# Graph layers: edge keys and values projected beside the neighbour sum, then gathered as one row an edge

### What is the reference?

```python
def L1(features, W, b, src, dst):               # features: h = relu(layernorm(x))
    total = sum(features, axis=0)
    neigh_sum = segment_sum(features[src], dst)
    h_NN = total - neigh_sum
    return h_NN / max(norm(h_NN), 1e-12) @ W.T + b

def L3(q_nodes, k_edges, v_edges, dst):         # dst is src of the graph here
    q = (q_nodes @ Wq.T + bq).reshape(n, 8, 16)
    k = (k_edges @ Wk.T + bk).reshape(e, 8, 16) # k_edges = edge_attr_128, 206250 x 128
    v = (v_edges @ Wv.T + bv).reshape(e, 8, 16) # v_edges = edge_attr_128_n2
    score = einsum("ehd,ehd->eh", q[dst], k) / 4
    ex = exp(score - segment_max(score, dst)[dst])
    w = ex / segment_sum(ex, dst)[dst]
    return segment_sum(v * w, dst) @ Wo.T + bo
```

### What does the change do?

`sum_edges` also takes the edge rows in their given order, 512 edges (a chunk) beside each of the first 403 groups: SyncE loads the key and value rows, TensorE transposes and projects them, ScalarE copies them, and one row of 264 numbers an edge (128 keys, then eight heads of 16 values and a one) is stored to a table in memory. The index list of a group is written three groups ahead instead of four. `attention_edges` gathers one row an edge from that table into four buffers and has no transposes or projections of edge rows; VectorE reads keys and values from the gathered row. The diff is cut to its core:

```diff
+KVW = D + D + 8
+NKV = -(-E // GE)
+KVP = NKV // U
+KVX = NKV - KVP * U
+
+
+def sum_edges(nc, const, tag, slots, group_block, table, acc, keys, values, wk, wv, kv):
+
 
...
+        raw = sb("raw", [P, 2, 2, G, D])
+        turned = sb("turned", [P, 2, G * P])
+        both = sb("both", [P, 2, G, KVW])
         sum_ps = pb("sum_ps", [P, U, 512])
+        turn_ps = pb("turn_ps", [P, 2, 512])
+        proj_ps = pb("proj_ps", [P, 2, 512])
...
+        def chunk_rows(k, last):
+
+            return slice(E - GE, E) if last else bass.ds(k * GE, GE)
+
+        def chunks_loop(engine, body):
+
+            for r in range(U):
+                body(r, r, True, False, True, False)
+            with engine.Fori(1, KVP) as i:
+                for r in range(U):
+                    body(i * U + r, r, False, False, True, False)
+            with engine.Fori(KVP, NG // U - 1) as i:
+                for r in range(U):
+                    body(i * U + r, r, False, False, False, False)
+            for r in range(U):
+                body(NG - U + r, r, False, True, r < KVX, r == KVX - 1)
+
+        def chunk_of(k, r, last):
+            return KVP * U + r if last else k
 
...
+                def load(c, r, tail):
+                    if not (isinstance(c, int) and c < 2):
+                        sp.wait_ge(s_turn, c * 2 - 2)
+                    for t, a in ((0, keys), (1, values)):
+                        sp.dma_start(raw[:, r % 2, t, :, :], a[chunk_rows(c, tail), :].rearrange("(p j) d -> p j d", j=G)
+                                     ).then_inc(s_raw[r % 2], 16)
+
+                def store(c, r, tail):
+                    sp.wait_ge(s_taken, c * 2 + 2)
+                    if tail:
+
+                        for n in range(2):
+                            sp.wait_ge(s_both[n], 16 * ((c + 1 - n) // 2))
+                    sp.dma_start(kv[chunk_rows(c, tail), :].rearrange("(p j) d -> p j d", j=G), both[:, r % 2, :, :]
+                                 ).then_inc(s_both[r % 2], 16)
+
+                load(0, 0, False)
+                for r in range(U):
+                    load(r + 1, (r + 1) % U, False)
+                    store(r, r, False)
...
+                def turned_copy(c, r):
+                    for t in range(2):
+                        act.wait_ge(s_turn, c * 2 + (t + 1))
+                        nc.scalar.copy(turned[:, t, :], turn_ps[:, t, :]).then_inc(s_turned, 1)
+
+                def take(c, r):
+                    act.wait_ge(s_proj, c * 2 + 1)
+                    if not (isinstance(c, int) and c < 2):
+                        act.wait_ge(s_both[r % 2], (c - r) * (16 // 2) + (r // 2) * 16)
+                    nc.scalar.copy(both[:, r % 2, :, 0:D], proj_ps[:, 0, :].rearrange("p (j d) -> p j d", j=G)).then_inc(s_taken, 1)
+                    act.wait_ge(s_proj, c * 2 + 2)
+                    nc.scalar.copy(both[:, r % 2, :, D:KVW].rearrange("p j (h c) -> p j h c", h=8)[:, :, :, 0:16],
+                                   proj_ps[:, 1, :].rearrange("p (j h c) -> p j h c", j=G, h=8)).then_inc(s_taken, 1)
+
+                def index(k, r):
                     nc.scalar.copy(idx[:, r, :], slot[:, bass.ds(k * G, G), 1]).then_inc(s_idx, 1)
-                groups_loop(act, index)
+
+                def group(k, r, first, last, chunk, tail):
+
+                    if not (first and r == 0) and not (last and r + U - 1 >= U):
+                        act.wait_ge(s_rows[(r + U - 1) % U], (k - r) * (16 * G // U) + (16 * G if r else 0))
+                        index(k + (U - 1), (r + U - 1) % U)
+                    if chunk:
+                        turned_copy(chunk_of(k, r, last), r)
+                        take(chunk_of(k, r, last), r)
+                for r in range(U):
+                    index(r, r)
+                chunks_loop(act, group)
 
...
+                def turn(c, r):
+                    for t in range(2):
+                        if t == 0:
+                            pe.wait_ge(s_raw[r % 2], (c - r) * (32 // 2) + (r // 2 + 1) * 32)
+                        if not (isinstance(c, int) and c == 0):
+                            pe.wait_ge(s_turned, c * 2 + (t - 1))
+                        for j in range(G):
+                            mm = pe.transpose(turn_ps[:, t, j * P:(j + 1) * P], raw[:, r % 2, t, j, :], const["ident"][:, :])
+                        mm.then_inc(s_turn, 1)
+
+                def project(c, r):
+                    for t, w in ((0, wk), (1, wv)):
+                        pe.wait_ge(s_turned, c * 2 + (t + 1))
+                        if not (isinstance(c, int) and c == 0):
+                            pe.wait_ge(s_taken, c * 2 + (t - 1))
+                        for j in range(G):
+                            mm = pe.matmul(proj_ps[:, t, j * D:(j + 1) * D], turned[:, t, j * P:(j + 1) * P], w[:, :],
+                                           start=True, stop=True)
+                        mm.then_inc(s_proj, 1)
+
+                def add_up(k, r, first):
...
+                def group(k, r, first, last, chunk, tail):
+                    if chunk:
+                        turn(chunk_of(k, r, last), r)
+                    add_up(k, r, first)
+                    if chunk:
+                        project(chunk_of(k, r, last), r)
+                chunks_loop(pe, group)
 
...
-def attention_edges(nc, const, tag, slots, group_block, keys, values, wk, wv, queries, shift, acc):
+def attention_edges(nc, const, tag, slots, group_block, kv, queries, shift, acc):
 
...
-        krow = sb("krow", [P, 2, G, D])
-        vrow = sb("vrow", [P, 2, G, D])
+        rows = sb("rows", [P, U, G, KVW])
...
-                    if not (first and r < 2):
-                        pool.wait_ge(s_row_ps, k * 2 - 2)
+                    if not first:
+                        pool.wait_ge(s_msg, k + (1 - U))
                     pool.sem_inc(s_past, 1)
-                    for t, ring, s in ((keys, krow, s_krow), (values, vrow, s_vrow)):
-                        for j in range(G):
-                            nc.gpsimd.indirect_dma_start(
-                                ring[:, r % 2, j, :], None, t[:, :],
-                                bass.IndirectOffsetOnAxis(ap=idx[:, r, j:j + 1], axis=0)).then_inc(s[r % 2], 16)
+                    for j in range(G):
+                        nc.gpsimd.indirect_dma_start(
+                            rows[:, r, j, :], None, kv[:, :],
+                            bass.IndirectOffsetOnAxis(ap=idx[:, r, j:j + 1], axis=0)).then_inc(s_rows[r], 16)
...
                 def group(k, r, first, last):
+                    act.wait_ge(s_z, k + 1)
+                    nc.scalar.activation(w[:, :, :], z[:, :, :], ACT.Exp).then_inc(s_w, 1)
                     if not last:
                         index(k + U, r)
-                    act.wait_ge(s_z, k + 1)
-                    nc.scalar.activation(w[:, :], z[:, :, :].rearrange("p j h -> p (j h)"), ACT.Exp).then_inc(s_w, 1)
                     if not (last and r + 2 >= U):
-                        for step in (key_rows, turned, value_rows, key_copy, value_copy):
-                            step(k + 2, (r + 2) % U)
+                        turned(k + 2, (r + 2) % U)
                     if not (last and r + 1 >= U):
                         rescale(k + 1, (r + 1) % U)
...
                     near, r1 = not (last and r + 1 >= U), (r + 1) % U
                     later, r2 = not (last and r + 2 >= U), (r + 2) % U
-                    between = {0: key_rows, 1: turn, 2: value_rows, 3: project_keys, 5: ask}
+                    between = {1: turn, 5: ask}
                     for h in range(H3):
                         if near:
                             spread(k + 1, r1, h)
@@ -1438,12 +1489,10 @@
                             between[h](k + 2, r2)
                         if h == 4:
                             add_up(k, r)
-                    if later:
-                        project_values(k + 2, r2)
                     if near:
                         look_up(k + 1, r1)
...
                 def products(k, r):
                     dve.wait_ge(s_query_ps, k + 1)
-                    dve.wait_ge(s_key, k + 1)
-                    nc.vector.tensor_tensor(prod[:, :], query_ps[:, :], key[:, :], ALU.mult).then_inc(s_prod, 1)
+                    dve.wait_ge(s_rows[r], (k - r) * (16 * G // U) + 16 * G)
+                    nc.vector.tensor_tensor(prod[:, :].rearrange("p (j d) -> p j d", j=G), query_ps[:, :].rearrange("p (j d) -> p j d", j=G),
+                                            rows[:, r, :, 0:D], ALU.mult).then_inc(s_prod, 1)
 
...
                 def messages(k, r):
-                    dve.wait_ge(s_value, k + 1)
                     dve.wait_ge(s_w, k + 1)
-                    nc.vector.tensor_tensor(msg[:, :, :], value[:, r % 2, :, :],
-                                            w[:, :].unsqueeze(2).to_broadcast([P, G * H3, HC3 + 1]), ALU.mult).then_inc(s_msg, 1)
```

(106 more changed lines are left out.)

### Where does the old version spend its time?

How to read it: one execution, slowest core, us unless ns; L and a number is a source line. 1 busy time by engine, 2 the same in 40 slices (tenths; PEclk the granted TensorE clock), 3 DMA queues, 4 the chain that set the end, 5 groups by cost and what they waited for, 6 DMA issues and landing times. The chain is left out here.

```text
span 22293.3 us, 376543 instructions
## 1 busy us (share of the span) xinstructions
PE 13865.4 (62%) x97116; PEld 12661.5 (57%) x97116; DVE 13158.8 (59%) x44848; ACT 6581.7 (30%) x18377; POOL 13788.2 (62%) x14201
## 2 busy tenths in 40 slices
PE   3222322247777677776444457777678888888887
PEld 1111011137777577775333347777678888888887
DVE  4222422238888588887111138888757777777775
ACT  0000000015555355554000015555423333333332
POOL 4777477746666466664777726666445555555554
PEclk7555555569999788898555558888888888888887
DMA  0000000022222422124211132212321111111113
GB/s 11 2 2 2 11 2 2 2 35 49 48 48 49 42 49 48 48 48 46 51 51 51 51 32 48 47 47 47 35 41 41 41 41 41 41 41 41 41 41 34
DMA packets 565859, 804.95 MB, mean 36 GB/s; under 512 B 354446, under 2 KB 387560, under 8 KB 564708
## 3 DMA queue, kind: packets, MB, share of 16 engines
q0 software_dynamic: 453888, 747.18, 16.1%
q1 hardware_dynamic: 111076, 50.16, 1.8%
HBM read 765.68 MB, written 30.75 MB: 36 GB/s over the span
## 5 line engine op out<-in xcount | busy, mean ns | idle before, releaser
L1490 DVE CUSTOM_DVE_ANT_0 e_junk<-e_spread_ps,e_far 128x512 bf16<-128x512 f32 x3648 | 2476.8, 689 | 1124.9 <-PE e_spread_ps L1412 993.7
L1288 POOL DMA_INDIRECT e_krow<-in_edge_attr,e_idx x1824 | 1772.7, 972 | 2040.0 <-PE e_row_ps L1377 1295.3
L419 POOL DMA_INDIRECT e_rows<-table,e_idx x1824 | 1795.0, 984 | 1298.2 <-issue 549.8
L1412 PE MATMUL e_spread_ps<-ident,e_score 128*128 128x128 f32 x14592 | 2455.1, 302 | 37.8 <-DVE e_gmax L1490 37.7
L419 POOL DMA_INDIRECT e0b_rows<-table,e0b_idx x1824 | 1769.8, 970 | 1136.8 <-issue 535.7
L419 POOL DMA_INDIRECT e0f_rows<-table,e0f_idx x1824 | 1801.7, 988 | 1071.6 <-issue 544.6
L965 POOL DMA_INDIRECT e_rows<-h_rows,e_idx x1824 | 1777.6, 975 | 733.8 <-issue 476.5
L1288 POOL DMA_INDIRECT e_vrow<-in_edge_attr_n,e_idx x1824 | 1722.4, 944 | 555.8 <-issue 490.3
L206 POOL DMA_INDIRECT by_target<-t_send,t_pos x1620 | 1568.2, 968 | 736.4 <-issue 449.7
L206 POOL DMA_INDIRECT by_source<-s_send,s_pos x1620 | 1566.9, 967 | 736.2 <-issue 446.7
L1412 PEld LDWEIGHTS e_spread_ps<-ident,e_score 128*128 128x128 f32 x14592 | 1977.8, 158 | 67.2 <-DVE e_gmax L1490 67.1
(11 more groups left out here) (405 smaller groups left out, 37694.4 us busy)
## 6 DMA issues: line engine op xcount, KB each, us to landing
e0f_rows<-table,e0f_idx POOLq DMA_INDIRECT x1824
e0b_rows<-table,e0b_idx POOLq DMA_INDIRECT x1824
e_rows<-h_rows,e_idx POOLq DMA_INDIRECT x1824
e_rows<-table,e_idx POOLq DMA_INDIRECT x1824
e_krow<-in_edge_attr,e_idx POOLq DMA_INDIRECT x1824
e_vrow<-in_edge_attr_n,e_idx POOLq DMA_INDIRECT x1824
by_target<-t_send,t_pos POOLq DMA_INDIRECT x1620
by_source<-s_send,s_pos POOLq DMA_INDIRECT x1620
```

Source lines behind the costliest of these rows:

```text
L419: nc.gpsimd.indirect_dma_start(rows[:, r, j, :], None, table[:, :], bass.IndirectOffsetOnAxis(ap=idx[:, r, j:j + 1], axis=0)).then_inc(s_r ...
L1288: nc.gpsimd.indirect_dma_start(ring[:, r % 2, j, :], None, t[:, :], bass.IndirectOffsetOnAxis(ap=idx[:, r, j:j + 1], axis=0)).then_inc(s[r ...
L1412: mm = pe.transpose(spread_ps[:, h % 2, j * P:(j + 1) * P], score[:, r % 2, j, h:h + 1].to_broadcast([P, P]), const["ident"][:, :])
L1490: nc.vector.tensor_tensor_reduce(junk[:, h % 2, :], spread_ps[:, h % 2, :], far[:, r % 2, :], 1.0, -2 * FAR, ALU.add, ALU.max, gmax[:, h:h ...
```

### How fast was the old version?

| | |
|---|---|
| time, median of 3 runs | 22313.62 us |
| span of the profiled execution | 22293.3 us |
| PE busy | 13865.4 us (62%) |
| DVE busy | 13158.8 us (59%) |
| POOL busy | 13788.2 us (62%) |
| ACT busy | 6581.7 us (30%) |
| DMA moved | 804.95 MB, mean 36 GB/s |

### What was expected?

It took TensorE's fixed order, 84% busy, to pace the last layer and GpSimd's issuing the neighbour sum. A 480 us gain less a 280 us loss left about 200 us: 22115 us, range 21700 to 22560 us.

### What happened to the run time?

Run time stayed within half a per cent, up by 0.3%.

The changed kernel takes 22384.31 us (median of 7 runs, 22360.59 to 22392.15) against 22311.61 us (7 runs) before: a ratio of 1.003, 95% interval 1.0019 to 1.0041. It is slower by 0.3%; 22115 us and a gain were forecast.

A forecast was written before the change was run, and what follows sets the result against it.

The forecast's parts named there:

- The gain in the last layer: Last layer: a group falls from about 12.85 to 11.8 us, a gain of 1.05 us x 456 = 480 us.
- 3.7 us of steps: Last layer: key and value products and two sets of four transposes leave TensorE's fixed order, some 3.7 us a group.
- The wait of the maxima: Last layer: VectorE's maxima wait 967 us for spread scores, 2.2 us a group; part of this stays.
- TensorE with more gaps gets less clock: Last layer: TensorE with more gaps may be granted less clock, one reason part of the wait stays; no size given.
- The cost beside the neighbour sum: Neighbour sum: two chunks take 11.6 us, 5.8 us each against 5.12 us, a loss of 0.7 us x 403 = 280 us.
- the transfer: Neighbour sum: store and the load behind it, about 1040 KB together, take 5.4 us, or 6.3 us beside the gathers.
- The danger named: Neighbour sum: TensorE stays at the half clock, giving about 22600 us; no chance of its own, slower overall 0.26.
- Its price: Neighbour sum at the half clock: 8 us of work a chunk would cost 1150 us.
- the gain of 850 us: Set against the half-clock cost of 1150 us: at most 850 us gained.

### Why was the prediction wrong?

The main cause of the outcome: the transposes and projections taken out of the last layer lay in time in which TensorE would have waited for VectorE, so that layer went only from 5854.6 to 5835.5 us, while the neighbour sum, where the same work went, grew from 2357.0 to 2490.2 us because each load of edge rows, issued behind a store, landed too late.

- The gain in the last layer, forecast at 480 us, is the step that failed. It reasoned that 3.7 us of steps leave TensorE's fixed order, that VectorE's maxima wait 2.2 us a group for spread scores (four transposes a head, which VectorE reduces to a maximum), and that part of that wait goes with the steps. The measured gain is 19 us. With TensorE kept at the full clock by idle transposes (of the identity, whose results nothing uses) the layer takes 5485.2 us with the old steps and 5448.7 us without, so they are worth 36.5 us at equal clock. That is little more than one loop of the same code differs between the traces (the neighbour sum's by 30 us), but the rows bear it out: of VectorE's waits before the eight maxima of a group one is shorter, by 0.08 us, and the rest are the same. An engine that is 84% busy in one fixed order looked like the limit; but its order is tied to VectorE's maxima, two spreads ahead, and between two groups it waits for VectorE's new maximum. The old steps ran in those waits.
- The wait of the maxima did shrink as reasoned, by 189 us (1079.5 us for spreads and accumulator before, 890.8 us after), but VectorE's wait for the look-up of the new maximum, from which it forms the logits, grew from 389.2 to 584.5 us. What shrank was mostly time at the half clock, not time behind the old steps: with idle transposes at the full clock the wait of the maxima is 771.2 us with the old steps in place and 740.5 us without them.
- That TensorE with more gaps gets less clock was said, and happened: 0.80 against 0.90. But it isn't what took the gain. Filling TensorE's gaps with idle transposes saves 386.8 us of the layer in the changed kernel and 369.4 us in the kernel before, a difference of 17 us.
- The cost beside the neighbour sum was forecast at 280 us, by a load that waits behind a store. The mechanism was right and the size wrong: 133 us, 5.44 us a group and not 5.8 us. The term that was too large is the transfer: the estimate was 6.3 us for a store and the load behind it, and the trace has 5.3 us from a store's issue to the load's last packet (median). With four buffers for the loads and each issued one chunk earlier the stage took 2346.5 us and the kernel 22227.36 us, 0.36% under the time before.
- The danger named, TensorE at the half clock beside the sum, didn't come about: the clock there was 0.94. Its price was too low in any case: 8 us a chunk is the edge work at half speed without the 2 us of sums that were counted beside it, and no row gives the gain of 850 us set against it.

In the neighbour sum alone the granted clock was 0.50, with TensorE busy for 242 us of 600; with the projections beside it, it was 0.94, with TensorE busy for 1103 us of 1500. The Trainium skill, "TensorE: Matmul & The Clock Gate", Part 1, has it that "the default state is throttled, and activity releases the throttle"; these rows agree. In the changed kernel's neighbour sum a store's first packet came 0.9 us after its issue and that of the load behind it 1.9 us after its own (medians). The Trainium skill, "DMA: Bandwidth & Descriptors", Queues, rings and completion order, says that an engine takes the descriptors of one ring in order; that agrees. Not all of the delay is of this kind: SyncE issues the load only after the store, and its stores waited 948.7 us of 1500 for ScalarE's copies. No run separates the two.

Open: the third layer, whose code is the same, took 2753.7 and 2761.0 us in two kernels without the change and 2709.4 to 2711.9 us in the five with it. No run tells why. Without those 44 us the change would have cost about 117 us.

### What carries over to other kernels?

A busy engine with a fixed order is the limit only if the other engines wait for the steps to be removed: see in the timeline what the waiting engine does while each such step runs, and price the step by that. Before work is moved to keep an engine free, hold its clock with idle work in the kernel as it stands; here 14 idle transposes a group ahead of the look-up, in the kernel before, gave 371 us by themselves, against the 36.5 us that the removed steps were worth at equal clock. Check that the idle work doesn't itself stand where the other engine waits. Where loads follow stores on one queue, look at how long before its use each load lands: with two buffers it was 0.5 us here, with four buffers and the issue one chunk earlier 3.6 us, and the wait for loads went from 396.8 to 2.4 us in 1500 us.

### What did the runs show of the hardware?

TensorE's clock moves between its two levels (0.50 is 1.2 GHz, 1.00 is 2.4 GHz) within a single group of 12 us. The changed kernel, TensorE alone, in neighbouring stretches of 1 us (bounds, length, busy time, clock, DMA share, GB/s):

```profile
19013.50:19014.50 1.00, 0.00 (x0) 1.00 0.52 131
19014.50:19015.50 1.00, 0.00 (x0) 1.00 0.36 85
19015.50:19016.50 1.00, 0.00 (x0) 1.00 0.14 55
19016.50:19017.50 1.00, 0.98 (x9) 1.00 0.00 0
19017.50:19018.50 1.00, 1.00 (x9) 0.78 0.00 0
19018.50:19019.50 1.00, 1.00 (x7) 0.50 0.00 0
19019.50:19020.50 1.00, 1.00 (x5) 0.50 0.00 0
19020.50:19021.50 1.00, 0.97 (x5) 0.51 0.00 0
19021.50:19022.50 1.00, 0.84 (x7) 1.00 0.00 0
```

The slow stretch comes after the idle time, when TensorE is at work again, so it falls on whatever comes next. What it costs depends on that: with 22 idle transposes a group ahead of the look-up the mean clock of the last layer was 0.96, yet it took 5670.4 us, against 5448.7 us at 1.00, and the slow stretch then met the sums and the query products; at 0.83, with 8 transposes, it took 5832.4 us, as at 0.80 without any (5835.5 us). The mean clock of a stage doesn't price it.
